# A mixture-of-experts layer: mixes behind the last O, contiguous weight halves, another order of the first expert loads, more banks for the first rows

## The diff under test

Eight mixes of the next tile move from the chains of the tile (two with each of the chunks 4 to 7) to behind the last O; ScalarE's scaling moves accordingly. Places and tokens of the tile before move from chunk 5 to behind the first logits, and half of the token products to the next tile; for the last tile, the vector engine makes four of the eight one-hot tables in a tile of its own. The weights of k and v are laid out so that a half is contiguous in each partition. Set two gets no fixed load, the loads of the first two groups are reordered, and one fixed load comes ahead of the gather. The first five blocks of rows are transposed into five banks and copied by ScalarE (0, 2, 4) and the vector engine (1, 3).

```diff
+        WKT, WVT = [[w[:, 4096 * i:4096 * i + 4096].rearrange("p (k m) -> p k m", k=KC) for i in range(2)]
+                    for w in SLOT[0:2]]
+        HOTL = W8[:, 7 * SL:7 * SL + 3072].bitcast(BF16)
...
             def tokens(t, bank, first, some):
+                if t > 1 and t < LAST and some[0] == 0:
+                    eng.wait_ge(*at("v_tok", t - 1))
+                opens, closes = (4, 3) if t == LAST else (0, 7)
                 for h in some:
-                    eng.wait_ge(*at("g_hot", t, h))
+                    eng.wait_ge(*at("v_hot" if t == LAST and h >= 4 else "g_hot", t, h))
+                    table = HOTL if t == LAST and h >= 4 else HOT
...
+                    if t > 2 and mc == 1:
+                        eng.wait_ge(*at("v_xg", t))
+                        tokens(t - 2, 6, 128, range(4))
+                    if t > 2 and mc == 3:
+                        tokens(t - 2, 6, 128, range(4, 8))
...
-                if t > 1:
-                    eng.wait_ge(*at("v_xg", t))
+                if t == LAST:
                     tokens(t - 1, 6, 128, range(4))
                 out_proj(t)
-                if t > 1:
+                if t == LAST:
                     tokens(t - 1, 6, 128, range(4, 8))
...
-            tokens(LAST, 4, 0, range(8))
+            tokens(LAST, 4, 0, (4, 5, 6, 7, 0, 1, 2, 3))
...
             def rows_t(blk):
                 eng.wait_ge(gsem[blk % RING], 16 * (blk // RING + 1))
-                if blk >= 1:
+                if blk >= GBLK:
                     eng.wait_ge(*at("a_xt", blk - 1))
+                bank = 3 + blk if blk < GBLK else 3
...
             def chain(t, mc):
                 i = mc % 2
-                lead = 6 if t == 0 else 4
+                lead = 6 if t == 0 else KC
...
+            def hots(h):
+                off = (h % 4) * 384
+                V.tensor_scalar(HOTL[:, off:off + 128], IOTA, RQ[:, 8 + h:9 + h], None, ALU.is_equal)
+                V.tensor_scalar(HOTL[:, off + 128:off + 256], IOTA, RQ[:, h:h + 1],
+                                128.0 * (4 * LAST - 4 + h % 4), ALU.is_equal, ALU.mult)
+                V.tensor_scalar(HOTL[:, off + 256:off + 384], IOTA, RQ[:, h:h + 1], c("token", 0, 1),
+                                ALU.is_equal, ALU.mult).then_inc(*up("v_hot", LAST, h))
...
-                    if t > 1 and mc == 5:
+                    if t == LAST and mc == 5:
                         places(t - 1)
                         tokens(t - 1)
                 if t == 1:
                     fold("wo")
+                mix(t + 1, range(8)) if more else None
                 norm0(t)
...
                 logits0(t)
+                if 1 < t < LAST:
+                    places(t - 1)
+                    tokens(t - 1)
...
-                    if more and mc >= 3:
-                        scale_x(t + 1, range(2 * mc - 6, 2 * mc - 4))
+                    if more and mc >= 6:
+                        scale_x(t + 1, range(2 * mc - 12, 2 * mc - 10))
...
             def load(n, quarter):
                 g = OFGROUP[n]
                 q = 4 * (g % 2) + quarter
-                if TURN[n] == 0:
+                if TURN[n] == 0 and g == 0:
                     eng.wait_ge(wsem[q], 16)
-                else:
+                elif TURN[n] > 0:
...
-            G.dma_start(half(WKT, 0), half(wk, 0)).then_inc(sem["d_wka"], 16)
+            G.dma_start(SLOT[0][:, 0:4096], wk_d[:, 0:4096]).then_inc(sem["d_wka"], 16)
...
             for t in range(1, NT):
+                if t > 2:
+                    hots(t - 2, range(4, 8))
...
-            hots(LAST, range(8))
+            eng.wait_ge(sem["d_x1"], 16 * 16)
+            first_load(2)
+            hots(LAST, range(4))
             eng.wait_ge(*at("v_tab", "idx"))
-            eng.wait_ge(sem["d_x1"], 16 * 16)
             gather(0)
             load(MEMBERS[0][0], 0)
             load(MEMBERS[0][0], 1)
-            first_load(0, 2)
-            first_load(0, 3)
+            first_load(3)
             gather(1)
             load(MEMBERS[0][0], 2)
             load(MEMBERS[0][0], 3)
-            for g in range(NGRP):
+            load(MEMBERS[0][1], 0)
+            load(MEMBERS[1][0], 0)
+            load(MEMBERS[0][1], 1)
+            for quarter in (1, 2, 3):
+                load(MEMBERS[1][0], quarter)
+            load(MEMBERS[2][0], 0)
+            load(MEMBERS[0][1], 2)
+            load(MEMBERS[0][1], 3)
+            gather(2)
+            load(MEMBERS[2][0], 1)
+            for g in range(1, NGRP):
...
-                if g == 0:
-                    first_load(1, 0)
-                    first_load(1, 1)
-                    load(MEMBERS[1][0], 0)
-                    load(MEMBERS[1][0], 1)
-                    first_load(1, 2)
-                    first_load(1, 3)
```

More of the change, by code:

```diff
@@ L98 @@
            "v_wo", "v_st", "v_z", "v_ln", "v_lg", "v_mask", "v_pre", "v_dst", "v_tab", "v_fin", "v_h", "v_yb",
-           "v_z1", "v_z2", "v_nm", "v_set", "v_omt", "v_rq", "v_tok",
+           "v_xt", "v_hot", "v_z1", "v_z2", "v_nm", "v_set", "v_omt", "v_rq", "v_tok",
            "g_hot", "g_x")
@@ L174, in build_once @@
         SLOT = [W8[:, i * SL:(i + 1) * SL].bitcast(BF16) for i in range(NSLOT)]
-        WKT, WVT, WRT, WOT = [w.rearrange("p (k m) -> p k m", k=KC) for w in SLOT[0:4]]
+        WRT, WOT = [w.rearrange("p (k m) -> p k m", k=KC) for w in SLOT[2:4]]
+        WKT, WVT = [[w[:, 4096 * i:4096 * i + 4096].rearrange("p (k m) -> p k m", k=KC) for i in range(2)]
+                    for w in SLOT[0:2]]
         O = W8[:, 4 * SL:4 * SL + 8192].bitcast(BF16).rearrange("p (k t) -> p k t", k=KC)
@@ L247, in _, with project @@
         def _(eng):
-            def project(bank, w, x, mc):
+            def project(bank, w, x, col):
                 for kc in range(KC):
-                    ins = T_.matmul(P[bank], w[:, kc, mc * 128:(mc + 1) * 128], x[:, kc, :],
+                    ins = T_.matmul(P[bank], w[:, kc, col * 128:(col + 1) * 128], x[:, kc, :],
                                     start=(kc == 0), stop=(kc == KC - 1))
@@ L315, in tokens @@
             def tokens(t, bank, first, some):
+                if t > 1 and t < LAST and some[0] == 0:
+                    eng.wait_ge(*at("v_tok", t - 1))
+                opens, closes = (4, 3) if t == LAST else (0, 7)
                 for h in some:
-                    eng.wait_ge(*at("g_hot", t, h))
+                    eng.wait_ge(*at("v_hot" if t == LAST and h >= 4 else "g_hot", t, h))
+                    table = HOTL if t == LAST and h >= 4 else HOT
                     for part in (1, 2):
-                        ins = T_.matmul(P[bank][:, first:first + 128], HOT[:, (h % 4) * 384:(h % 4) * 384 + 128],
-                                        HOT[:, (h % 4) * 384 + part * 128:(h % 4) * 384 + part * 128 + 128],
-                                        start=(h == 0 and part == 1), stop=(h == 7 and part == 2))
+                        ins = T_.matmul(P[bank][:, first:first + 128], table[:, (h % 4) * 384:(h % 4) * 384 + 128],
+                                        table[:, (h % 4) * 384 + part * 128:(h % 4) * 384 + part * 128 + 128],
+                                        start=(h == opens and part == 1), stop=(h == closes and part == 2))
                     ins.then_inc(*up("p_tok", t, h))
@@ L340, in attention @@
                         eng.wait_ge(*at("v_xg", 2))
-                    project(mc % 2, WKT, MK[b], mc).then_inc(*up("p_k", t, mc))
+                    project(mc % 2, WKT[mc // 4], MK[b], mc % 4).then_inc(*up("p_k", t, mc))
                     if mc == 0:
@@ L352, in attention @@
                         eng.wait_ge(*at("v_z", t - 1, 2))
-                    project(2 + mc % 2, WVT, MV[b], mc).then_inc(*up("p_v", t, mc))
+                    project(2 + mc % 2, WVT[mc // 4], MV[b], mc % 4).then_inc(*up("p_v", t, mc))
                     if t > 0:
@@ L434, in rows_t @@
                 eng.wait_ge(gsem[blk % RING], 16 * (blk // RING + 1))
-                if blk >= 1:
+                if blk >= GBLK:
                     eng.wait_ge(*at("a_xt", blk - 1))
+                bank = 3 + blk if blk < GBLK else 3
                 for k in range(KC):
-                    ins = T_.transpose(PB[3][:, k * 128:(k + 1) * 128],
+                    ins = T_.transpose(PB[bank][:, k * 128:(k + 1) * 128],
                                        XG[:, blk % RING, k * 128:(k + 1) * 128], IDB)
@@ L443, in weights @@
                 s = OFGROUP[n] % 2
-                eng.wait_ge(wsem[4 * s + quarter], 16 * (TURN[n] + 2))
+                eng.wait_ge(wsem[4 * s + quarter], 16 * (TURN[n] + 2 - s))
                 return SLOT[4 * s + quarter]
@@ L450, in up_unit @@
                 each = 4 // WIDTH[n]
-                eng.wait_ge(*at("a_xt", FIRST[n + 1] - 1))
+                eng.wait_ge(*at("a_xt", FIRST[n + 1] - 1 if n > 0 else 2))
+                if n == 0:
+                    eng.wait_ge(*at("v_xt", 3))
                 for piece in range(PIECES[n]):
```

(71 more changed lines are left out.)

2 lines of the change are left out of this document (1 added, 1 removed).

## What the kernel has to compute

```python
xk, xv, xr = [x * m + xx * (1 - m) for m in (mix_k, mix_v, mix_r)]   # xx: x one token earlier
k, v, r = xk @ Wk.T, xv @ Wv.T, xr @ Wr.T
state = kv_t + decay * state                # over time, kv = k * v
o = r_t * (time_first * kv_t + state)
x = _layernorm(x + (_layernorm(o) * ln_g + ln_b) @ Wo.T)
scores = sigmoid(x @ gate_w.T); _, sel = top_k(scores + expert_bias, 2)
out = sum over e of (square(relu((x * w_e) @ w_up[e].T)) @ w_down[e].T)   # w_e: score of e where chosen
x = _layernorm(x + out)
```

## Where the time went without the edit

| what | value |
|---|---|
| measured time, median of 3 runs (lowest to highest) | 1205.29 us (1204.39 to 1208.9) |
| the profiled execution | 1205.31 us, span 1203.8 us |
| spans of the eight cores | 1174.3 to 1203.8 us |
| PE, DVE, ACT, POOL busy | 943.0, 487.9, 341.0, 293.7 us |
| mean granted clock of TensorE, cores 0 to 7 | 0.876 to 0.885 |
| HBM read | 432.62 MB |

### Profiler output for the unedited kernel

One profiled execution on the slowest core, in us unless ns is written; L12 is line 12 of the kernel. 1 busy time (PEld: TensorE's weight loads), 2 busy tenths in 40 slices (PEclk: granted clock), 3 DMA queues, 4 the chain that ended last, 5 costly groups with the idle time before them and its releaser, 6 DMA issues.

```text
span 1203.8 us, 17077 instructions; the slowest of 8 cores (1174.3 to 1203.8 us)
## 1 busy us (share of the span) xinstructions
PE 943.0 (78%) x6009; PEld 535.8 (45%) x6009; DVE 487.9 (41%) x1096; ACT 341.0 (28%) x534; POOL 293.7 (24%) x284
## 2 busy tenths in 40 slices
PE   1589978969879751899469999997999899999300
PEld 0254335436355320464144454554667566675100
DVE  4267495877977743112103232121112111221286
ACT  4043234345353230321101312211213122220066
POOL 1000030260453427313021020210211211010383
PEclk9879977978978875899779999998989899999755
DMA  9981015005002090978969599596666757100687
GB/s 165 203 207 71 1 71 172 4 1 174 3 10 97 1 175 27 156 148 165 183 111 171 135 159 210 89 191 132 135 142 127 166 123 140 45 10 28 210 259 246
DMA packets 38259, 146.31 MB, mean 122 GB/s; under 512 B 11424, under 2 KB 15648, under 8 KB 33184
## 3 DMA queue, kind: packets, MB, share of 16 engines
q0 software_dynamic: 24064, 98.74, 43.7%
q1 hardware_dynamic: 14112, 46.49, 11.0%
HBM read 432.62 MB, written 23.07 MB: 379 GB/s over the span
## 4 chain that ended last, share of the span: by engine, by line
PE 58%; DMA 13%; DVE 12%; issue 8%; POOL 5%; another core or an unknown queue 1%; ACT 1%; DVEq 1%; ACTq 0%; POOLq 0%; SPq 0%
PE U L476 21%; PE U L461 20%; PE U L250 7%; DMA W<-wx,WIDX 6%; PE U L398 5%; DVE W L517 3%; PE U L264 3%; DMA W<-wx 2%; DMA W<-wv 2%; POOL W L1410 2%; DVE W L525 2%; PE U L438 1%; PE U L286 1%; DMA W<-y,PI 1%
## 5 line engine op out<-in xcount | busy, mean ns | idle before, releaser
L476 PE MATMUL U<-W,F 128*128 128x512 bf16 x1280 | 287.9, 383 | 39.2 <-DMA W<-wx,WIDX 36.1
L461 PE MATMUL U<-F,W 128*128 128x128 bf16 (+2 forms) x2560 | 291.1, 276 | 8.8 <-issue 7.7
L250 PE MATMUL U<-F,W 128*128 128x512 bf16 x896 | 212.8, 401 | 52.2 <-DMA W<-wk 24.8
L461 PEld LDWEIGHTS U<-F,W 128*128 128x128 bf16 x2560 | 213.1, 100 | 87.6 <-issue 13.2
L476 PEld LDWEIGHTS U<-W,F 128*128 128x128 bf16 x1280 | 124.5, 99 | 186.9 <-issue 48.5
L1228 ACT ACTIVATE F<-U 128x512 bf16<-128x512 f32 x160 | 95.4, 597 | 374.9 <-PE U L461 345.2
L1314 POOL DMA_INDIRECT W<-wx,WIDX x80 | 79.4, 993 | 490.6 <-PE U L476 239.7
L1033 DVE TENSOR_TENSOR F<-F 128x512 bf16<-128x512 bf16 x160 | 68.2, 427 | 246.0 <-ACT F L1228 244.7
L250 PEld LDWEIGHTS U<-F,W 128*128 128x128 bf16 x896 | 91.1, 103 | 171.4 <-issue 80.2
L1040 DVE CAST F<-U 128x1024 bf16<-128x1024 f32 x40 | 49.0, 1225 | 269.2 <-PE U L476 250.7
L1291 POOL TENSOR_TENSOR W<-W,F 128x1024 f32<-128x1024 f32 x16 | 41.3, 2607 | 245.9 <-DMA W<-xr 245.8
(11 more groups left out here) (212 smaller groups left out, 667.2 us busy)
## 6 DMA issues: line engine op xcount, KB each, us to landing
W<-wx POOLq DMA_DIRECT2D x8, 2048.0 KB
y<-F SPq DMA_DIRECT2D x40, 256.0 KB
F<-xt SPq DMA_DIRECT2D x4, 2052.0 KB, 11.2
W<-xr SPq DMA_DIRECT2D x16, 512.0 KB, 8.8
out<-W SPq DMA_DIRECT2D x16, 512.0 KB
W<-wo SPq DMA_DIRECT2D x1, 4096.0 KB, 47.4
x<-W SPq DMA_DIRECT2D x16, 256.0 KB, 10.1
F<-x POOLq DMA_DIRECT2D x1, 4096.0 KB, 15.8
```

The lines of the kernel that those rows point to most:

```text
L250: ins = T_.matmul(P[bank], w[:, kc, mc * 128:(mc + 1) * 128], x[:, kc, :], start=(kc == 0), stop=(kc == KC - 1))
L461: ins = T_.matmul(P[q % 3][:, i * cols:(i + 1) * cols], w[:, k, (hb % 8) * 128:(hb % 8 + 1) * 128], XTT[g % 2][:, k, off:off + cols], star ...
L476: ins = T_.matmul(P[4 + 2 * (blk % 2) + half], HT[:, k, off:off + 128], w[:, k, :], start=(k == 0), stop=(k == HC - 1))
```

## Measured

New time over old: 0.9686, so faster.

The changed kernel takes 1171.0 us (median of 4 runs, 1163.07 to 1201.09) against 1207.1 us for the kernel before; the ratio is 0.9686, 95% interval 0.9615 to 0.9758, so about 38 us less by the ratio and 36.1 us by the medians, where 49 us had been forecast. The profiled execution took 1172.55 us, span 1171.0 us.

A forecast was written before the change was run, and what follows sets the result against it. Three stretches bound differently: the start perhaps by DMA bytes, attention tiles by the lagging vector engine, experts by queued loads. Terms 5 + 16 + 3 + 9 + 5 + 20 = 58 us, less 9 us, gave 1156 us, range 1130 to 1182.

The forecast's parts named there:

- The start: Warm-up: TensorE waits 24.8 us for the first half of Wk; contiguous halves ask for fewer, longer pieces, counted as 5 us.
- The mixes, and with them places and tokens, out of the chains: Attention tiles: behind the last O the chains catch up; two waits for the square of O and the first tile gain 16 us.
- Places, tokens and token products: Attention tiles: deferring half the token products takes 3 us of the 19.3 us of waits for HOT off those tiles.
- four one-hots on the vector engine: Between attention and experts: eight one-hots arrive 2.24 us apart; four made by the vector engine at the same time save 9 us.
- five banks and two copying engines: Between attention and experts: the first five transpose blocks wait for copies out of one bank; removing this saves 5 us.
- The expert loads: Experts: down products wait 27.37 us behind a queue with loads not yet needed; of 36.1 us such waits, 20 us gained.
- The reading that the bytes stay: Expert loads: the fixed loads are replaced by indirect ones, so most bytes stay.
- What was taken off: Whole kernel: 9 us off the sum for a lower granted clock where TensorE idles less, and for later DMA waits.

## Afterwards

### Why the prediction was right, and where its steps were wrong

The forecast was 1156 us, range 1130 to 1182, faster with a chance of 0.92; the measured 1171.0 us lies in the range, and 36 to 38 us came of the 49 that were forecast.

**The main cause.** The kernel is faster because TensorE reaches the first expert matmul 22.9 us earlier (mean over the cores, 489.3 to 466.4 us) and then waits 22.8 us less for expert weights (35.0 to 12.2 us). The first part carries more: with all expert loads put back as they were the kernel still had 0.9798 of the time before (interval 0.9714 to 0.9883), 24.3 us less; the new loads add the step from there to 0.9686 (0.9615 to 0.9758), about 13.5 us. At the end of the last down product, the mark that all kernels share, the two parts are 25.2 and 16.5 us.

**The sum.** The terms came to 58 us: 24 in the attention part, 14 between it and the experts, 20 in the experts. The marks have 41.7: 13.2 (the last output projection ended at 422.3 us instead of 435.5), 9.7 and 18.8. The step that failed is in the attention part. That the total came nearer than its terms, 49 against 36 to 38 us, is in good part luck, because 9 us had been taken off mainly for a clock that did not fall.

**The start (contiguous halves of Wk and Wv), forecast 5 us.** With the halves strided again, the first real tile's output projection ended 4.0 us later. The mechanism was another than thought: the first projection did not come sooner but later (24.79 to 37.60 us on core 7), since it then waited for the mixes of x and no longer for Wk, and what was saved is the pause of 16.17 us halfway through the warm-up tile. The Trainium skill, in DMA: Bandwidth & Descriptors, section Specifications, asks for at least 512 bytes in a transfer for full rate; by that rule alone the change would have brought nothing, because the old pieces were 512 values of 4 bytes long in memory. This case's traces show more than that: the pause is 13.3 to 20.0 us long, by core, with the short pieces put back, and gone with the long ones.

**The mixes, and with them places and tokens, out of the chains, forecast 16 us with the first tile among the gainers.** This is the step that failed. The forecast said that behind the last O "the vector engine mostly waits for the output projection, so the 6 us of mixes should fit". That holds for tiles 2 and 3, where the move of the mixes brings 6.0 to 7.4 us, and not for the first real tile. There the vector engine first folds Wo (9.61 us on core 7), then makes the eight mixes, and ScalarE's copy of the folded bias waits for the eighth of them, and GpSimd's residual additions for that copy (they start at 160.98 us, and at 153.05 with the mixes of this tile back in the chains). The move cost 8.9 us: the output projection ended at 180.7 us instead of 171.8. With the mixes put back in the chains in all tiles the kernel took 0.9656 of the time before, level with the changed kernel's 0.9686; put back in the first tile alone it took 0.9581, 1150.92 us beside 1200.92. So no gain of the mixes is left in the whole change, and in one tile it gave up 12.7 us by the ratios, 9.1 of them at this output projection; how the rest arose is not shown.

**Places, tokens and token products, forecast 3 us beside their share in the 16.** With all of them put back, and the copy of the gate result with them, tiles 2 to 4 took 251.4 us against 241.6, 9.8 us more, of which 4.5 (core 7) are TensorE's wait for that copy, which no term of the sum had. With the mixes' 6.0 to 7.4 us this makes up what tiles 2 and 3 gained (90.1 to 79.3 and 84.8 to 78.9 us). The time did not show it: that run had 0.9681 of the time before, against 0.9686.

**The handover (four one-hots on the vector engine, forecast 9 us; five banks and two copying engines, 5 us).** With both put back, the first transpose came 8.4 us later after the last output projection, and the first up matmul 2.8 us later after that (cores 4 to 7). The one-hots were sized about right. The banks were not: the transposes now wait for the gathered rows (1.37 us before the second). On cores 2 and 3 of the changed kernel the copies out of the banks also stood still, on core 3 for 10.26 us on the vector engine and 9.32 us on ScalarE, released by nothing on the core that the trace shows, and the first up matmul came 46.7 and 50.3 us after the last output projection where the other cores have 41.7 to 43.3; no run explains this.

**The expert loads (another order, no fixed loads in set two, one fixed load ahead of the gather), forecast 20 us.** They brought 22.8 us less of DMA waits, 16.5 us at the end of the down products, 13.5 us in the time. The reading that the bytes stay was right (98.74 and 98.73 MB in the software queue). On core 7 the longest such wait fell from 27.37 us, before the down products of the second unit, to 9.67 us, before the up products of a later one. Of the 23.1 us of waits that old loads bring back, putting only the early fixed load behind the gather brought back 4.4, and up to 9.5 against other kernels that have it early; the rest is with the order and the fixed loads of set two, which were not taken apart.

**What was taken off.** 9 us were taken off for a lower granted clock and for later DMA waits. The clock was 0.876 to 0.885 of the 2.4 GHz level over the cores before and 0.890 to 0.907 after. Without its waits the expert part took 578.1 us before and 578.2 after (means of the four cores, in each kernel, on whose die TensorE had no idle time marked "issue", which the profile puts down to no other engine or transfer), so the clock cost nothing there. New waits did come, 9.67 us before the up products of a later unit, and stand inside the 12.2 us above.

**Does an earlier start of the experts arrive?** Two runs look as if it did so only in part. With the token work as before the tiles were 9.8 us longer and the kernel was level; with the handover as before (all eight one-hots on GpSimd, one bank) the stretch to the first up matmul was 11.2 us longer and 3.6 us (0.9716 against 0.9686) showed in the time, 1.6 us at the end of the down products on cores 4 to 7, whose expert part was 6.6 us shorter. It would fit that the DMA queue is the limit of the first groups. But another pair speaks against it: with the mixes of the first tile back in the chains the experts started at 454.9 us, with the token work as before at 474.5, and their expert parts were alike (594.4 and 595.5 us, DMA waits 8.6 and 8.8), so those 19.6 us arrived whole. The differences in time of these two runs are smaller than their intervals, the changed kernel has the most DMA waits of the six kernels with the new order and the early load (12.2 us against 7.1 to 12.0), and one execution of each was profiled. So it stays open whether anything was waited away.

**One die pays.** In each of the nine profiled executions TensorE had gaps marked "issue", in which nothing visible held it, on the cores of one die and next to none on the other. The slowest core is then one of that die. Waits of TensorE in the expert part of the changed kernel, core 2:

```profile
PE U L475 <- issue: 10.4, 15, 1.4
PE U L450 <- issue: 4.8, 9, 0.6
PE U L475 <- ACT F L1265: 4.4, 2, 3.4
PE U L490 <- issue: 4.0, 3, 1.4
```

and core 7 of the same execution, from its first up matmul to its last down matmul:

```profile
PE U L475 <- DMA W<-wx,WIDX: 15.3, 3, 9.7
PE U L490 <- DMA W<-wx,WIDX: 2.6, 2, 2.1
```

Core 7 went from 1203.8 to 1144.4 us, while the slowest became core 2 with 1171.0: the gaps had moved from die 1 (9.2 us in the mean of its cores) to die 0 (13.6 us). The Trainium skill, in Runtime: NRT & Kernel Launch, section Instruction fetch mechanics, has instructions streamed by each sequencer through a DMA queue of its own, in blocks, at a cost that is mostly hidden. No run here shows that the gaps are such fetches; by "mostly hidden" the expert part would be alike on both dies, and it is 17.7 us apart (611.6 and 593.9 us), with 13.6 us of gaps on the one and none on the other.

### What to carry to other kernels

Moving work behind a barrier of one engine is free only where that engine waits there; look at each repetition of the stage, since a first tile with extra work (here the folding of Wo) can reverse the sign. Ask, too, what other engines wait for the work that is moved: here a copy on ScalarE and additions on GpSimd moved with it. Read the marks of all cores, because with a metric of the slowest core one die's gaps of 9 to 14 us stand in every time. And before a rule is made of how much of an earlier start arrives, look at every pair of kernels: of 8.2 us at the first expert matmul 1.6 arrived at the end of the expert part in one pair, and all of 19.6 in another.

### What the runs showed that was not expected

- Contiguous weight loads delayed the first projection by 13 us (24.79 to 37.60 us on core 7) and still brought the tile forward.
- The issue gaps of TensorE stood on die 1 in five executions and on die 0 in four, never on both: 9.2 to 13.6 us in the mean of the die that had them, 0.1 on the other. The rest of the expert part, without waits, is 7 to 9 us longer there too (before 585.3 against 578.1 us, changed 587.2 against 578.2).
- A mix of the vector engine took 0.75 us (median of 84 on core 7 of the changed kernel) where none of GpSimd's additions ran, and 1.6 to 2.8 us in the four that ran beside one.
